# Clearing the expert queues by position over four steps, and start-up loads in another order

### What does this kernel compute?

```python
x = x + attention(layernorm(x), ctx_1024)      # 16 heads of 8, rope on q and k,
                                               # each query sees keys q-64 .. q
# experts: 8, two for each token, capacity 1281
probs = softmax(layernorm(x).reshape(-1, 128) @ router_w.T)
k_probs, k_idx = top_k(probs, 2)
rank = position of the pair in its expert, in token order
keep = rank < capacity
buf = zeros((8, capacity, 128)).at[expert, slot].add(tokens)
out_buf = silu(buf @ w1) @ w2
x = x + sum over the two of out_buf[expert, slot] * gate
```

### What was edited?

Clearing is cut by position: one transfer clears 256 rows in the queues of four experts (two for each group of 256 positions), because batch j can only reach the first 256(j+1) positions. It is issued over the steps -2 to 3, with the rest of the rows and the clearing of the output's spare rows in step 3, and the scattering of batches 0, 1 and 2 waits for its own share. The constants are loaded in parts with semaphores of their own. GpSimd's clearing of v_sb and xs, the mask copies and the bias product move to later steps, and steps 2 and 3 are written out too.

```diff
-        FIRST, LOOP, END, LAST = -4, 2, 10, 18
+        FIRST, LOOP, END, LAST = -4, 4, 10, 18
+        FILLS = 5
...
             load_x(0, 0)
+            sp.dma_start(cst[:, IDENT:IDENT + P], consts[:, IDENT:IDENT + P]).then_inc(S["ident_in"], 16)
+            sp.dma_start(cst[:, EXPERT:CONSTS], consts[:, EXPERT:CONSTS]).then_inc(S["columns_in"], 16)
             load_context(0, 0)
-            sp.dma_start(cst[:], consts).then_inc(S["consts_in"], 16)
-            sp.dma_start(wts[:], weights).then_inc(S["consts_in"], 16)
-            sp.dma_start(cbias[:], col_bias).then_inc(S["consts_in"], 16)
+            sp.dma_start(wts[:], weights).then_inc(S["weights_in"], 16)
+            sp.dma_start(cbias[:], col_bias).then_inc(S["weights_in"], 16)
+            sp.dma_start(cst[:, COSQ:EXPERT], consts[:, COSQ:EXPERT]).then_inc(S["consts_in"], 16)
+            load_x(1, 1)
             sp.dma_start(rbias[:], row_bias.unsqueeze(0).to_broadcast([P, DIM])).then_inc(S["consts_in"], 16)
             sp.dma_start(cst16[:], consts16).then_inc(S["consts_in"], 16)
...
-            load_x(1, 1)
...
-            def empty_queues(first, last):
-                for e in range(first, last):
-                    sp.dma_start(queues[e * QUEUE:(e + 1) * QUEUE, :].rearrange("(p r) c -> p r c", p=INIT_P),
-                                 empty[:]).then_inc(S["init_out"], 16)
-
             load_context(1, 1)
 
-            sp.wait_ge(S["init_made"], 1)
-            sp.dma_start(out[ALL:ALL + QUEUE, :].rearrange("(p r) c -> p r c", p=INIT_P),
-                         empty[:, :, 0:DIM]).then_inc(S["dump_out"], 16)
-            empty_queues(0, 2)
-            REST_OF_QUEUES = [(2, 4), (4, 6), (6, 7), (7, 8)]
+            slots = queues[0:EXPERTS * QUEUE, :].rearrange("(e q) c -> e q c", q=QUEUE)
+
+            def empty_slots(j, half):
+
+                sp.dma_start(slots[4 * half:4 * half + 4, TOKENS * j:TOKENS * (j + 1), :].rearrange(
+                    "e (p r) c -> p e (r c)", p=INIT_P),
+                    empty[:, 0:16, :].rearrange("p (e r) c -> p e (r c)", e=4)).then_inc(S[f"filled{j}"], 16)
+
+            def fill(k):
+
+                if k == -2:
+                    sp.wait_ge(S["init_made"], 1)
+                for n in ((2 * k + 3, 2 * k + 4) if k > -2 else (0,)):
+                    if n < 2 * FILLS:
+                        empty_slots(n // 2, n % 2)
+                if k == 3:
+                    sp.dma_start(slots[:, TOKENS * FILLS:QUEUE, :].rearrange("e p c -> p e c"),
+                                 empty[:, 0:EXPERTS, :]).then_inc(S[f"filled{FILLS - 1}"], 16)
+                    sp.dma_start(out[ALL:ALL + QUEUE, :].rearrange("(p r) c -> p r c", p=INIT_P),
+                                 empty[:, :, 0:DIM]).then_inc(S["dump_out"], 16)
...
-                    empty_queues(*REST_OF_QUEUES[k + 2])
+                    fill(k)
...
                     if u == 3:
+                        if isinstance(k, int) and k == -3:
+                            pe.wait_ge(S["weights_in"], WEIGHT_LOADS)
...
+                    if u == 6 and isinstance(k, int) and k == -3:
+                        mm(cb[:, 0:DIM], cbias[:, 4:5].to_broadcast([P, P]), wts[:, WO:WO + DIM]).then_inc(S["vbias_mm"], 1)
...
-            pe.wait_ge(S["consts_in"], CONST_LOADS)
-
-            mm(cb[:, 0:DIM], cbias[:, 4:5].to_broadcast([P, P]), wts[:, WO:WO + DIM]).then_inc(S["vbias_mm"], 1)
+            pe.wait_ge(S["ident_in"], 16)
...
                 norm1(k, par, 2)
+                if isinstance(k, int) and k == -2:
+                    masks(0)
...
+                if isinstance(k, int) and k == -3:
+                    dve.wait_ge(S["columns_in"], 16)
+                    dve.wait_ge(S["consts_in"], CONST_LOADS)
                 rope(k, "roped_q", "q_mm", m0, 0, COSQ, 0, 0)
...
-                if isinstance(k, int) and k == FIRST:
-                    start()
                 rope(k, "roped_k", "k_mm", m2, 1, COSK, 2, 0)
                 rope(k, "roped_k", "k_mm", m2, 1, COSK, 2, 1)
-                if isinstance(k, int) and -3 <= k < -1:
-                    masks(k + 3)
+                if isinstance(k, int) and k == -3:
+                    start()
+                if isinstance(k, int) and k == -2:
+                    masks(1)
...
-                pool.wait_ge(S["init_out"], 16 * EXPERTS)
+                for n in ([j] if isinstance(j, int) and j < 2 else range(2, FILLS)):
+                    pool.wait_ge(S[f"filled{n}"], 48 if n == FILLS - 1 else 32)
...
+            def value_columns(n):
+                g.memset(v_sb[n][:], 0.0).then_inc(S["v_ones"], 1)
+                g.memset(xs[n][:, 10, :], 0.0).then_inc(S["xs_cleared"], 1)
+                pool.wait_ge(S["v_ones"], 2 * n + 1)
+                g.memset(v_sb[n][:, :, :, HD:2 * HD], 1.0).then_inc(S["v_ones"], 1)
...
+                if isinstance(k, int) and -3 <= k < -1:
+                    value_columns(k + 3)
```

More of the change, by code:

```diff
@@ L191, in build @@
         S = {}
-        for name in """consts_in masks_in pack_rows_in masks_made vbias_mm obias_s x_in c_in bias_s bias_made init_made spare_made init_out dump_out v_ones counted half_set
+        for name in """ident_in columns_in weights_in consts_in masks_in pack_rows_in masks_made vbias_mm obias_s x_in c_in bias_s bias_made init_made spare_made filled0 filled1 filled2 filled3 filled4 dump_out v_ones counted half_set
             stats1_s mv1_s var1_s rstd1_s xn1_s xt_mm xct_s q_mm k_mm roped_q roped_k qk_s part1 rest_s part2 part3
@@ L219, in after_same @@
                 eng.wait_ge(S[f"{name}{(par + ahead) % 2}"], n * per + per)
-        CONST_LOADS = 5 * 16
+        WEIGHT_LOADS = 2 * 16
+        CONST_LOADS = 3 * 16
         PACK_ROWS = 6 * 16
@@ L440, in _ @@
             experts(sp, body2)
-            sp.wait_ge(S["init_out"], 16 * EXPERTS)
+            for j in range(FILLS):
+                sp.wait_ge(S[f"filled{j}"], 48 if j == FILLS - 1 else 32)
             sp.wait_ge(S["dump_out"], 16)
@@ L1251, in rows_out @@
                                          ).then_inc(S[f"scattered{par}"], 16)
-            def start():
[L1254 to L1261, removed]
+            def value_columns(n):
[3 more added lines that the diff above has]
+                g.memset(v_sb[n][:, :, :, HD:2 * HD], 1.0).then_inc(S["v_ones"], 1)
+            def start():
+                pool.wait_ge(S["columns_in"], 16)
                 g.tensor_copy(count[:], cst[:, START:START + 8]).then_inc(S["counted"], 1)
```

### What did one profiled run look like?

The page is one execution under the profiler, slowest core; times in us unless marked ns, Lnnn a source line. Parts: engine busy times, 40 slices in busy tenths (PEclk is TensorE's granted clock), DMA queues, the critical chain, the costliest instruction groups (busy, mean ns, idle before and its releaser), DMA issues.

```text
span 552.8 us, 16515 instructions
## 1 busy us (share of the span) xinstructions
PE 410.0 (74%) x5570; PEld 320.5 (58%) x5570; DVE 342.1 (62%) x1055; ACT 261.8 (47%) x578; POOL 344.5 (62%) x289
## 2 busy tenths in 40 slices
PE   2464698989999999999979610899887977878300
PEld 2243476767777677677757510688676866766200
DVE  4785477878888888888866530576563655634200
ACT  1112255536545554555645301788765855846000
POOL 7442024567777777786755773048778778786774
PEclk9996799989999999999999755799988989989555
DMA  8997778678877878787973345236455455342332
GB/s 182 222 228 188 193 183 227 165 158 184 177 178 185 187 165 180 165 182 173 193 138 40 49 76 112 86 64 118 66 109 88 62 82 78 61 37 20 33 28 19
DMA packets 89039, 70.24 MB, mean 127 GB/s; under 512 B 9120, under 2 KB 75936, under 8 KB 88480
## 3 DMA queue, kind: packets, MB, share of 16 engines
q1 hardware_dynamic: 68000, 60.09, 42.2%
q0 software_dynamic: 20992, 9.53, 19.6%
HBM read 38.85 MB, written 30.74 MB: 126 GB/s over the span
## 4 chain that ended last, share of the span: by engine, by line
POOL 26%; issue 17%; DMA 5%; PE 5%; DVE 1%; ACT 1%; POOLq 0%; SPq 0%; DVEq 0%; ACTq 0%
POOL out L1325 17%; POOL queues L1249 7%; PE bank L451 4%; DMA out<-ys,row_token 4%; POOL base L1281 1%; DMA xs<-queues 1%; DMA queues<-rows,index 1%; PE bank L670 1%; DVE maxima L874 0%; DVE xTp L1135 0%; DVE ys L1184 0%; POOL qk L1295 0%; ACT xTp L815 0%; POOL parts L1301 0%; POOL rest L1298 0%
## 5 line engine op out<-in xcount | busy, mean ns | idle before, releaser
L1325 POOL DMA_INDIRECT out<-ys,row_token x88 | 139.1, 1581 | 69.2 <-DVE ys L1184 31.4
L874 DVE TENSOR_REDUCE maxima<-bank 128x4 f32<-128x512 f32 x128 | 87.2, 685 | 46.2 <-PE bank L451 44.9
L1249 POOL DMA_INDIRECT queues<-rows,index x64 | 100.5, 1570 | 19.7 <-issue 19.3
L742 ACT ACTIVATE probs<-bank 128x512 f32<-128x512 f32 x128 | 76.4, 597 | 67.1 <-PE bank L451 66.9
L451 PE MATMUL bank<-xTp,w1p 128*128 128x512 f32 (+1 forms) x288 | 71.2, 402 | 13.8 <-DVE xTp L1135 13.8
L451 PEld LDWEIGHTS bank<-xTp,w1p 128*128 128x128 f32 x288 | 53.5, 212 | 26.1 <-issue 8.3
L451 PE MATMUL bank<-k_pack,q_pack 128*64 128x128 bf16 x1024 | 54.8, 232 | 16.9 <-DMA k_pack<-k_scratch 14.9
L845 ACT ACTIVATE hid<-bank 128x512 f32<-128x512 f32 (+1 forms) x96 | 53.3, 555 | 28.0 <-PE bank L451 26.8
L1184 DVE TENSOR_TENSOR ys<-bank,row_gate 128x512 f32<-128x512 f32 (+1 forms) x24 | 14.4, 602 | 79.4 <-DMA out<-ys,row_token 78.5
L451 PE MATMUL bank<-hidp,w2p 128*128 128x512 f32 (+1 forms) x288 | 62.9, 368 | 0.1
L451 PE MATMUL bank<-q_pack,k_pack 128*128 128x64 bf16 x1024 | 53.2, 196 | 12.1 <-DMA q_pack<-maxT 10.9
(11 more groups left out here) (113 smaller groups left out, 664.4 us busy)
## 6 DMA issues: line engine op xcount, KB each, us to landing
k_pack<-k_scratch SPq DMA_DIRECT2D x64, 192.0 KB, 3.9
q_pack<-q_scratch SPq DMA_DIRECT2D x64, 128.0 KB, 3.2
queues<-empty SPq DMA_DIRECT2D x8, 682.5 KB, 7.5
xs<-queues SPq DMA_DIRECT2D x8, 650.0 KB
q_scratch<-parts SPq DMA_DIRECT2D x16, 192.0 KB
k_scratch<-parts SPq DMA_DIRECT2D x16, 192.0 KB
xin<-in_x SPq DMA_DIRECT2D x16, 128.0 KB, 3.1
cin<-in_ctx SPq DMA_DIRECT2D x16, 128.0 KB, 3.3
```

The costliest lines, as they stand in the source:

```text
L742: nc.scalar.activation(probs[u % 2][:], bb[u % 2][:], ACT.Exp).then_inc(S["prob_s"], 1)
L874: v.reduce_max(maxima[par][:, 4 * hg:4 * hg + 4, i2], ab[u % 2][:].rearrange("p (h c) -> p h c", c=P), AX).then_inc(S["max_s"], 1)
L1249: g.indirect_dma_start(queues, bass.IndirectOffsetOnAxis(ap=index[par][:, n:n + 1], axis=0), rows[par][:, n // TILES, n % TILES, :], None, ...
L1325: g.indirect_dma_start(out, bass.IndirectOffsetOnAxis(ap=row_token[par][0:n, t:t + 1], axis=0), ys[s][0:n, col // P, :], None, compute_op= ...
```

### What were the times without the change?

| | |
|---|---|
| time, median of 3 | 554.7 us (552.88 to 557.61) |
| the profiled execution | 554.79 us, span 552.8 us |
| granted TensorE clock, mean | 0.892 |
| PE busy | 410.0 us, 74% |
| VectorE (DVE) busy | 342.1 us, 62% |
| GpSimd (POOL) busy | 344.5 us, 62% |
| ScalarE (ACT) busy | 261.8 us, 47% |
| queues<-empty | 8 issues, 682.5 KB each |
| moved by DMA | 70.24 MB, mean 127 GB/s |

### Did it help?

New time over old: 1.0137, so slower.

The kernel after the change takes 561.86 us (median of 10 runs, 559.42 to 567.14), the kernel before 554.59 us beside it (10 runs, 552.85 to 558.8): a ratio of 1.0137, with a 95% interval of 1.0097 to 1.0177. It is slower by some 7.3 us. The profiled execution took 558.87 us, with a span of 557.1 us.

The account below looks back on a forecast made before the run. Where the change acts, the kernel was taken as a chain from load to packs, not yet a full pipeline. Terms of -3.5 - 4 - 1 + 3 = -5.5 us gave 549 us, range 542 to 556.

Parts of the forecast that it names:

- The constants and the first normalisation: At the start, TensorE needs only the identity and memsets stand later: first transposes near 6 us, dependents 3 to 4 us earlier.
- Less clearing ahead of the stores of batch 1, 4 us: In early transfers, less queue clearing (0.5 MB for 1.4 MB) and no 2 MB at the start: 4 us off TensorE's k_pack waits.
- 1 us from the clock: On TensorE, 1 us gained for a granted clock that fell to 0.73 after the idle stretch.
- 3 us given back in the full pipeline: Steps 2 and 3 get 1.06 MB and about 1.5 MB of clearing, 5 and 7 us of traffic: 3 us lost.
- the sign: For the whole kernel, a net gain of 5.5 us; chance of faster by over 1% 0.52.
- The way to the other side, 558 us: Clearing delays scratch stores and packs by its whole length in steps 2 and 3, some 12 us against 8.5 gained; slower 0.13.

### Why was the prediction wrong?

The main cause of the loss of 7.3 us is where the clearing stands in a step. It was issued at the end of a step, ahead of the next step's scratch stores and of the small transfer that brings the row maxima (maxT) into q_pack. TensorE waits for these next. With the same transfers issued behind them instead, the kernel took 550.49 us, and 550.04 us when they were issued one step later in that same place, against 561.86 us. The bytes themselves cost the smaller part. The four steps with most of the clearing took 15.0 us longer than in the kernel before (82.34 us for 67.37 us); in the two kernels with the other place they took 6.1 and 5.3 us longer.

- **The constants and the first normalisation.** I forecast the first transposes near 6 us and a gain of 3 to 4 us. They came at 5.84 us, and the first scratch store 3.88 us earlier. This step was right. With only the clearing put back to its old form, though, the kernel took 553.05 us beside 554.62 us of before, a ratio with an interval across 1: the start's gain ends by batch 1 if the 2 MB of clearing at the start are kept.
- **Less clearing ahead of the stores of batch 1, 4 us.** The mechanism was right. The last part was stored 0.09 us after it was ready and not 4.46 us. The lead grew from 3.88 to 6.56 us at batch 2, so the term was 2.7 us, not 4. The place of the clearing counts here too: its next 1.06 MB went out at 44.50 us, ahead of the store of batch 2, and in the two kernels with the other place, where it stands behind other transfers, the lead at batch 2 was 9.3 and 10.3 us.
- **1 us from the clock.** This missed. The granted clock from 38 to 52 us was 0.72 for 0.73 before, and from 14 to 42 us it was 0.52, where it had been 1.00. TensorE started earlier, ran until 11.80 us, and then waited 5.6 us for the second batch's context; from 17 to 42 us the granted clock was 0.50 (1.2 GHz). Such a fall need not follow: with the clearing on a second queue the same wait was 4.9 us and the clock from 14 to 42 us stayed at 1.00. What the low clock cost at the start was not separated. In the hole of step 3 the granted clock fell to 0.50 after TensorE had gone idle (136 to 139.7 us) and was 0.61 in the 6 us behind it, where a group of eight matmuls took 0.61 us for 0.41 us. The Trainium skill, in "TensorE: Matmul & The Clock Gate", Part 1, gives 1.2 GHz as the engine's level after idleness and 2.4 GHz after activity. The trace agrees at the hole of step 3.
- **3 us given back in the full pipeline.** This step failed, and with it the sign. It measured 17.4 us: from 6.56 us ahead at batch 2 to 10.86 us behind at batch 8. I had compared the added bytes with the free share of the DMA engines over a step. Even by that measure the 3 us were too few, and no working stands behind them: at a share of 0.85 a step of 16.5 us has 2.5 us free, and 1.5 MB at 200 GB/s are 7.5 us, so 5 us overfill it. The larger fault is the measure itself, since that share is an average. What counts here is whether the traffic stands between something that is ready and the engine that waits for it. In step 3 the maxima were ready at 125.52 us and their transfer was issued at 137.24 us, behind 1.5 MB of clearing, two packs and the stores, where the kernel before had 3.4 us between the two. Even steps 0 and 1, which got 1.06 MB for 0.70 MB, lost 2.1 and 2.6 us.
- **The way to the other side, 558 us.** It had the mechanism, clearing that delays stores by its whole length, but only for steps 2 and 3. Steps 2 and 3 did lose 10.4 us for the 12 forecast. But steps 0 and 1 lost 4.6 us more and the two steps behind the last clearing 2.5 us, and the lead had been 6.6 us and not 8.5 us, so 561.86 us came out. It deserved more than 0.13. Taking only the 0.69 MB for the output's spare rows out of step 3 gave 4.0 us back (557.89 us), near their own length of 3.5 us at 198 GB/s.

What else could have done it was taken apart. The new loads, masks and written-out steps cost nothing that shows (553.05 us with all of them and the old clearing). The new clearing alone, in the kernel before, took 564.47 us. The new shape of the transfers on the old timetable took 555.24 us, which can't be told from before. A second queue, with ScalarE issuing the clearing, took 560.62 us, by its ratio some 3 us less than the kernel after with overlapping intervals, but the four steps that hold most of the clearing took 84.98 us for 82.34 us: packs in SyncE's own queue still needed up to 2.2 us each to issue, at a DMA share of 1.01. So a queue of their own does not let them past the clearing. How much of the 17.4 us is the lower clock behind each wait, and how much the waits themselves, stays open.

### What carries over to other kernels?

Bulk traffic that must run inside a pipeline goes directly behind the transfers that the next engine waits for, and ahead of those that are needed last; moving it within the step was worth some 11 us here, with no byte less. It is still not free: some 5 to 6 us of cost stayed. Before such a change is costed, write down the issue order of one step, with the time at which each transfer is ready and the time at which its reader needs it. The mean DMA share of a step says only whether the bytes fit. When a tiny transfer becomes the longest wait, look at what was issued just ahead of it.

### What did the hardware show that was not expected?

- The issue of a pack on SyncE took 0.5 to 0.6 us as a rule and 2.1 to 2.3 us right behind clearing, and it was as long (up to 2.20 us) where the clearing was in ScalarE's queue. A high DMA share alone does not make it long: with the clearing behind the first maxT transfer and one step later, packs between 92 and 98 us took 0.45 to 0.59 us to issue at a share of 0.99.
- A higher DMA share need not mean a slower kernel: from 75 to 160 us that same kernel (550.04 us) had a share of 0.99 and 211 GB/s, the kernel after (561.86 us) 0.76 and 178 GB/s. It is not without loss either: the kernel before kept TensorE busy for 77.36 of these 85 us at a share of 0.76, and this one for 75.51 us.
- Two normalisations of 128 x 128 took 3.78 us on VectorE while GpSimd cleared v_sb, and 0.60 us when that clearing was issued later. Where it stands now, an addition on VectorE that takes 0.17 us elsewhere took 2.09 us (at 18.54 us, beside the memset at 18.73 us). That one engine slows the other is argued from these coincidences and not shown, since no run tried it by itself.
